# Recurrent products of the third and fourth LSTM with whole fp32 weights and states, and a new order of units

### What is the reference?

```python
x = x + gnn(layernorm(x), ...)       # below
x = x + ffn(layernorm(x), ...)

# gnn
h = relu(einsum('ts,bsh->bth', adj, x @ Wg0 + bg0))
h = relu(einsum('ts,bsh->bth', adj, h @ Wg1 + bg1))
for p in range(1, 5):
    nw = T // p
    wins = h[:, :nw * p, :].reshape(B * nw, p, H)
    last = lstm_last(Wih[p-1], Whh[p-1], bih[p-1], bhh[p-1], wins)
    h = h.at[:, arange(nw) * p + (p - 1), :].set(last.reshape(B, nw, H))

# one step of an LSTM, p steps in a window, h = c = 0 at first
g = x_t @ Wih.T + h @ Whh.T + bias
i, f, gg, o = split(g, 4)
c = sigmoid(f) * c + sigmoid(i) * tanh(gg)
h = sigmoid(o) * tanh(c)

# ffn
idx = argmax(x @ router_w.T + router_b)
out = relu(relu(x @ W1[idx] + b1[idx]) @ W2[idx] + b2[idx])
```

### What was edited?

The recurrent weights of the third and fourth LSTM are no longer split: one fp32 matmul per gate reads the loaded weight and the whole fp32 state in place of three fp32r matmuls. Their high and low parts are no longer made (`lw` numbers shift: lw1 and lw2 are now ih3 and ih4), and only the last step of a window writes a high and a low state, those that go back among the tokens. The order of units is new on all four engines.

```diff
--- before.py
+++ after.py
@@ -112,8 +112,8 @@
 
 
 LSTM_WEIGHTS = ["ih1", "ih2", "hh2", "ih3", "hh3", "ih4", "hh4"]
-SPLIT_WEIGHTS = ["ih1", "ih3", "hh3", "ih4", "hh4"]
-WHOLE_WEIGHTS = ["ih2", "hh2"]
+SPLIT_WEIGHTS = ["ih1", "ih3", "ih4"]
+WHOLE_WEIGHTS = ["ih2", "hh2", "hh3", "hh4"]
 
 
 NBLOCK = 4
@@ -157,24 +157,24 @@
 
 ORDER = {
     "PE":
-        "warm10 t0 gb wc t2 t1 u0 t3 u1 u2 y0 y1 y2 z0 u3 z2 z1 a0 a1 y3 X00 z3 X10 a2 a3 X20 X30 X40 X50 Et0 X41  "
-        "H41 Ex0 X51 El0 H51 Eo0 Ew00 Ew01 Eb00 Eb01 X60 Et1 Eb02 X61 H61 Eb03 Ex1 X62 El1 H62 Eq00 Eo1 Eq01 Eq02  "
-        "Eb10 X63 Eb11 X64 Et2 H64 Eb12 Eq03 X65 Ex2 H65 Eb13 El2 X66 H66 Eq10 Eo2 Eq11 Eq12 Eb20 Et3 Eq13 Eb21 Eq20  "
-        "Eb22 Ex3 Eq21 Eb23 El3 Ew31 Eq22 Ew30 Eo3 Eq23 Eb30 Eb31 Eb32 Eq30 Eb33 Eq31 Eq32 Eq33",
+        "warm10 t1 t0 wc t2 gb u1 u0 t3 u2 y1 y2 y0 z1 z2 z0 u3 a1 y3 a0 a2 z3 X00 X10 a3 X20 X30 X40 X50 Et0 X41 H41  "
+        "Ex0 X51 El0 H51 Eo0 Ew00 Eb00 Ew01 Eb01 Eq00 Eb02 X60 Et1 Eb03 X61 H61 Ex1 X62 El1 H62 Eq01 Eo1 Eq02 Eq03  "
+        "Eb10 X63 Et2 Eb11 X64 H64 Ex2 Eb12 X65 H65 X66 El2 Eb13 H66 Eo2 Eq10 Eq11 Eb20 Eq12 Et3 Eb21 Eb22 Eq13 Eb23  "
+        "Ex3 Eq20 Eq21 El3 Ew30 Eq22 Eq23 Eo3 Ew31 Eb30 Eb31 Eb32 Eb33 Eq30 Eq31 Eq32 Eq33",
     "ACT":
-        "load table t0 wc gb t1 t2 y0 t3 lw0 adj y1 y2 a0 ew0 ew1 a1 y3 ew2 G00 G10 a2 T00 T10 a3 lw1 G20 G30 T20  "
-        "T30 lw2 G40 hb0 T40 G50 eb hb1 T50 G41 Ex0 hb2 T41 hb3 lw3 G51 Eo0 T51 lw4 Em00 G60 T60 Em01 Em02 ew3 G61  "
-        "Ex1 T61 Em03 G62 Eo1 T62 Em10 G63 T63 G64 T64 Em11 Em12 Ex2 G65 Em13 T65 G66 Eo2 T66 Em20 Em21 Ex3 Em22  "
-        "Em23 Eo3 Em30 Em31 Em32 Em33",
+        "load table t1 wc t0 t2 gb y1 adj y2 t3 lw0 y0 a1 y3 a0 a2 ew0 ew1 G00 G10 a3 T00 T10 G20 G30 T20 T30 G40 ew2  "
+        "T40 hb0 G50 lw1 hb1 lw2 eb T50 Ex0 G41 T41 hb2 G51 Eo0 hb3 Em00 T51 Em01 ew3 Em02 G60 T60 G61 Em03 Ex1 T61  "
+        "G62 Eo1 T62 G63 T63 Em10 G64 Em11 T64 Ex2 G65 T65 Em12 G66 Eo2 Em13 T66 Em20 Em21 Em22 Ex3 Em23 Eo3 Em30  "
+        "Em31 Em32 Em33",
     "DVE":
-        "ls0 ls1 ls3 ls2 u0 u1 u2 z0 u3 z1 a0 z2 eb0 a1 eb1 eb2 z3 C00 C10 a2 K00 a3 K10 eb3 C20 C30 K20 K30 eb4 C40  "
-        "Es0 K40 C50 En0 b1 K50 C41 Ex0 K41 Ep0 Eg0 Ec0 Er0 Eh0 C51 L41 K51 L51 Em00 Es1 C60 K60 L60 Em01 En1 Em02  "
-        "C61 Ex1 K61 L61 Ep1 Eg1 Ec1 Er1 Eh1 C62 Em03 K62 L62 C63 Em10 K63 L63 Es2 C64 En2 K64 L64 Em11 Em12 Ex2 C65  "
-        "Ef0 Ep2 K65 L65 Eg2 Ec2 Er2 Eh2 C66 K66 L66 Em13 Es3 Ef1 Em20 En3 Em21 Ex3 Em22 Ep3 Eg3 Ec3 Er3 Eh3 Em23  "
-        "Ef2 Em30 Em31 Em32 Em33 Ef3",
+        "ls1 ls2 ls0 u1 ls3 u2 u0 z1 z2 z0 u3 a0 a1 eb0 eb1 z3 a2 C00 C10 a3 K00 K10 C20 C30 K20 K30 eb2 eb3 C40 Es0  "
+        "K40 C50 eb4 En0 K50 Ex0 C41 Ep0 Eg0 b1 Ec0 Er0 Eh0 K41 C51 Em00 L41 K51 L51 Em01 Es1 C60 Em02 K60 En1 C61  "
+        "Ex1 K61 Ep1 Eg1 Ec1 Er1 Em03 Eh1 C62 K62 L62 Ef0 C63 Es2 K63 En2 Em10 C64 Em11 K64 Ex2 C65 K65 Em12 Ep2 Eg2  "
+        "Ec2 Er2 Eh2 C66 K66 L66 Em13 Em20 Es3 Em21 En3 Ef1 Ex3 Em22 Em23 Ep3 Eg3 Ec3 Er3 Eh3 Ef2 Em30 Em31 Em32 Em33  "
+        "Ef3",
     "Pool":
-        "const0 lp0 lp1 const1 lp2 gbias lp3 mask lw0a lw0b ew0a ew0b ew1a ew1b ew2a ew2b e10 lw1a lw1b e20 e11 e12  "
-        "e13 lw2a lw2b p0 hb0 hb1 e21 hb2 e22 hb3 e23 e30 e31 lw3a lw3b p1 ew3a lw4a e4 ew3b lw4b p2 p3",
+        "const0 mask lp1 lp2 lp0 gbias const1 lp3 lw0a lw0b ew0a ew0b ew1a e10 e11 ew1b e20 e12 e13 ew2a p0 e21 hb0  "
+        "lw1a lw1b hb1 hb2 e22 e23 e30 hb3 e31 ew2b lw2a p1 lw2b ew3a ew3b e4 p2 p3",
 }
 
 
@@ -221,7 +221,7 @@
         adj_even_odd = sb("adj_even_odd", [P, KT * T])
         wc = sb("wc", [P, P])
         lw_hi, lw_lo = hi_lo("lw", [P, len(SPLIT_WEIGHTS), 4 * P])
-        lw_whole = sb("lw_whole", [P, 2, 4 * P])
+        lw_whole = sb("lw_whole", [P, len(WHOLE_WEIGHTS), 4 * P])
         ew_hi, ew_lo = hi_lo("ew", [P, 2 * E * HE])
         router = sb("router", [P, 2, E], F32R)
         ew_raw = sb("ew_raw", [P, 2 * E * HE + E])
@@ -242,7 +242,6 @@
         hin_hi, hin_lo = hi_lo("hin", [P, GB, T])
 
         hb_hi, hb_lo = hi_lo("hb", [P, T, GB])
-        hs_hi, hs_lo = hi_lo("hs", [P, 2, WIDEST])
         gact = sb("gact", [P, 4, 4, WIDEST])
 
         lw_raw = sb("lw_raw", [P, len(SPLIT_WEIGHTS), 4 * P])
@@ -594,7 +593,7 @@
             def high_states_there(i):
 
                 if i > 0:
-                    pe.wait_ge(h_hi_ready[REST], i)
+                    pe.wait_ge(h_hi_ready[REST], 1)
                     return
                 pe.wait_ge(hb_hi_even, GB)
                 for u in (PAIR0, PAIR1):
@@ -603,7 +602,7 @@
             def low_states_there(i):
 
                 if i > 0:
-                    pe.wait_ge(h_lo_ready[REST], i)
+                    pe.wait_ge(h_lo_ready[REST], 1)
                     return
                 pe.wait_ge(hb_lo_even, GB)
                 for u in (PAIR0, PAIR1):
@@ -673,17 +672,11 @@
 
                 k = REST
                 p, s = STREAMS[k][i]
-                w, N, u = SPLIT_WEIGHTS.index(f"hh{p}"), width(k, i), BUFFER[k]
-                pe.wait_ge(lw_lo_made, 2 * w + 2)
-                pe.wait_ge(h_hi_ready[k], i)
+                w, N, u = WHOLE_WEIGHTS.index(f"hh{p}"), width(k, i), BUFFER[k]
+                pe.wait_ge(lw_loaded[p - 1], 32)
+                pe.wait_ge(hf_ready[k], i)
                 for q in products_of(k, s):
-                    c = slice(q * P, q * P + P)
-                    nc.tensor.matmul(gate_ps(k, i, q), lw_hi[:, w, c], hs_hi[:, u // 2, 0:N], start=False, stop=False)
-                    nc.tensor.matmul(gate_ps(k, i, q), lw_lo[:, w, c], hs_hi[:, u // 2, 0:N], start=False, stop=False)
-                pe.wait_ge(h_lo_ready[k], i)
-                for q in products_of(k, s):
-                    c = slice(q * P, q * P + P)
-                    nc.tensor.matmul(gate_ps(k, i, q), lw_hi[:, w, c], hs_lo[:, u // 2, 0:N],
+                    nc.tensor.matmul(gate_ps(k, i, q), lw_whole[:, w, q * P:q * P + P], hf[:, u // 2, 0:N],
                                      start=False, stop=True).then_inc(gate_ready[k], 1)
 
             def to_rows(src):
@@ -1008,11 +1001,11 @@
                 if is_last(k, i):
                     s = STREAMS[k][i][1]
                     return h_final(k, i), lambda v: as_tokens(v, k), in_tokens(hb_hi, k, i, s), in_tokens(hb_lo, k, i, s)
-                return hf[:, u // 2, 0:N], lambda v: v, hs_hi[:, u // 2, 0:N], hs_lo[:, u // 2, 0:N]
+                return hf[:, u // 2, 0:N], lambda v: v, None, None
 
             def splits(k, i):
 
-                return k == REST or k >= PAIR0 and is_last(k, i)
+                return k >= PAIR0 and is_last(k, i)
 
             def new_h(k, i):
 
@@ -1036,7 +1029,7 @@
                     nc.vector.tensor_tensor(x2T[:, cols(NBLOCK - 1)], h_final(k, i), xT[:, cols(NBLOCK - 1)], ALU.add)\
                         .then_inc(x2T_ready[NBLOCK - 1], 1)
                     return
-                dve.wait_ge(h_hi_ready[k], i + 1 if k == REST else 1)
+                dve.wait_ge(h_hi_ready[k], 1)
                 whole, shaped, hi, lo = h_of_step(k, i)
                 lo_of(lo, shaped(whole), hi).then_inc(h_lo_ready[k], 1)
```

### What does the profiler show before the change?

The page is one execution under the profiler, slowest core; times in us unless marked ns, Lnnn a source line. Parts: engine busy times, 40 slices in busy tenths (PEclk is TensorE's granted clock), DMA queues, the critical chain, the costliest instruction groups (busy, mean ns, idle before and its releaser), DMA issues.

```text
span 90.5 us, 1758 instructions; the slowest of 8 cores (89.1 to 90.5 us)
## 1 busy us (share of the span) xinstructions
PE 83.3 (92%) x576; PEld 73.9 (82%) x576; DVE 62.4 (69%) x172; ACT 51.3 (57%) x125; POOL 35.4 (39%) x77
## 2 busy tenths in 40 slices
PE   4999999869949999889999999999999999999970
PEld 1358998668928888769999998999999989999960
DVE  1057635279975798995898895759998698484640
ACT  0514361499999996847785474547673622415410
POOL 7019990199997879057430006630000002000000
PEclk9999999999999999999999999999999999999999
DMA  0798998800000000000000000000001001000201
GB/s 0 186 340 184 325 304 300 295 33 0 0 4 7 0 0 0 0 0 7 0 0 0 0 0 0 7 0 0 0 0 58 0 11 58 0 0 0 65 0 58
DMA packets 2715, 5.07 MB, mean 56 GB/s; under 512 B 433, under 2 KB 1170, under 8 KB 2578
## 3 DMA queue, kind: packets, MB, share of 16 engines
q1 hardware_dynamic: 2416, 4.56, 16.5%
q10 hardware_dynamic: 290, 0.39, 1.5%
HBM read 4.43 MB, written 0.52 MB: 55 GB/s over the span
## 4 chain that ended last, share of the span: by engine, by line
PE 70%; DMA 14%; ACT 4%; SPq 3%; DVE 3%; issue 2%; DVEq 0%
DMA ew_raw<-in_expert_w 14%; PE bank L525 7%; PE bank L526 7%; PE bank L527 7%; PE bank L636 6%; PE bank L781 4%; PE bank L782 4%; PE bank L785 4%; PE bank L647 4%; PE bank L763 4%; PE bank L681 3%; PE bank L682 3%; PE bank L686 3%; PE bank L692 2%; PE bank L577 2%
## 5 line engine op out<-in xcount | busy, mean ns | idle before, releaser
L881 ACT ACTIVATE gact<-bank,gbias 128x256 f32<-128x256 f32 (+1 forms) x52 | 21.4, 493 | 10.8 <-PE bank L686 7.8
L901 ACT ACTIVATE hm_hi<-bank 128x512 fp32r<-128x512 f32 x16 | 9.2, 595 | 6.2 <-PE bank L527 5.5
L928 DVE SCALAR_TENSOR_TENSOR hm_lo<-bank,hm_hi 128x512 fp32r<-128x512 f32 x16 | 10.7, 685 | 1.6 <-ACT hm_hi L901 1.5
L449 POOL TENSOR_TENSOR x2T<-h_of_p,xT 128x64 f32<-128x64 f32 (+6 forms) x18 | 7.0, 413 | 12.2 <-DVE h_of_p L1029 12.2
L421 POOL TENSOR_TENSOR ve<-mv,eps 128x2 f32<-128x2 f32 x8 | 1.8, 227 | 20.6 <-DVE mv L937 20.6
L781 PE MATMUL bank<-hm_hi,ew_hi 128*128 128x256 f32 x32 | 8.9, 302 | 0.0
L525 PE MATMUL bank<-xn2T_hi,ew_hi 128*128 128x256 f32 x24 | 8.8, 365 | 0.0
L782 PE MATMUL bank<-hm_hi,ew_lo 128*128 128x256 f32 x32 | 8.2, 279 | 0.0
L887 ACT ACTIVATE tc<-cell 128x256 f32<-128x256 f32 (+1 forms) x15 | 6.4, 434 | 2.8 <-DVE cell L1003 2.1
L429 POOL TENSOR_TENSOR lw_lo<-lw_raw,lw_hi 128x256 fp32r<-128x256 f32 x10 | 7.9, 802 | 0.0
L636 PE MATMUL bank<-h_of_p,lw_whole 128*128 128x256 f32 x28 | 6.8, 382 | 1.2 <-DVE h_of_p L1029 1.2
(11 more groups left out here) (140 smaller groups left out, 240.1 us busy)
## 6 DMA issues: line engine op xcount, KB each, us to landing
lw_raw<-in_lstm_w SPq DMA_DIRECT2D x5, 256.0 KB, 11.5
ew_raw<-in_expert_w SPq DMA_DIRECT2D x1, 1040.0 KB, 12.8
x_nat<-in_x_nat SPq DMA_DIRECT2D x2, 256.0 KB, 4.8
lw_whole<-in_lstm_w SPq DMA_DIRECT2D x2, 256.0 KB, 7.4
xT<-in_xT SPq DMA_DIRECT2D x1, 512.0 KB, 9.3
out_x<-x_nat SPq DMA_DIRECT2D x4, 128.0 KB, 1.9
adj<-in_adjT ACTq DMA_DIRECT2D x1, 256.0 KB, 6.1
gw<-in_gnn_w ACTq DMA_DIRECT2D x1, 128.0 KB, 4.9
```

The costliest lines, as they stand in the source:

```text
L881: nc.scalar.activation(gact[:, BUFFER[k], q, 0:N], gate_ps(k, i, q), ACT.Tanh if q == G_ else ACT.Sigmoid, bias=gbias[:, b:b + 1]).then_in ...
L901: nc.scalar.activation(hm_hi[i % NHM][:, :], mid_bank(k, j)[:, :], ACT.Relu).then_inc(hm_hi_ready, 1)
L928: return nc.vector.scalar_tensor_tensor(out=dst, in0=src, scalar=0.0, in1=hi.bitcast(F32), op0=ALU.max, op1=ALU.subtract)
```

### How fast was the old version?

| | us |
|---|---|
| time, median of 3 (lowest to highest) | 92.03 (91.79 to 92.43) |
| span of the profiled execution, slowest core | 90.5 |
| span of the 8 cores | 89.1 to 90.5 |
| TensorE matmul busy | 83.3 (92%) |
| VectorE busy | 62.4 (69%) |
| ScalarE busy | 51.3 (57%) |
| GpSimd busy | 35.4 (39%) |

### Did it help?

Change in run time: +1.3%.

| | before | after |
|---|---|---|
| time, median of 4 (lowest to highest) | 91.91 us (91.64 to 92.43) | 93.11 us (92.96 to 93.38) |
| ratio of the times, 95% interval | | 1.0128 (1.0085 to 1.0170) |
| spans of the 8 cores, profiled execution | 89.1 to 90.5 us | 89.4 to 90.3 us |
| TensorE busy; its matmuls and weight loads | 83.3 us, 576 and 576 | 84.0 us, 556 and 556 |
| VectorE, ScalarE, GpSimd busy | 62.4, 51.3, 35.4 us | 56.6, 51.8, 31.3 us |

The account below looks back on a forecast made before the run. TensorE, busy without a gap from 39.54 to 87.50 us, was taken as the bound there. Terms 1.6 - 1.2 - 0.2 - 0.3 = -0.1, with 0.3 us allowed for small waits, gave 91.6 us, between 90.5 and 92.9.

Parts of the forecast that it names:

- -2.0 us of waits saved: TensorE waits the new order was to save: 1.2 (relus), 0.2 (X60), 0.3 (last first-LSTM state), 0.3 us (small waits).
- Every added pass counts: Five recurrent steps of third and fourth LSTM, TensorE gapless: fp32 adds 1.8 us, 1.6 with steps whose passes were already slower.
- The relus ahead of the cast win 1.2 us: ScalarE's cast waits for expert weights; with both relus ahead of it, TensorE's 1.19 us idle time goes.
- The wait for the last first-LSTM state shrinks by 0.3 us: TensorE's wait for the last first-LSTM state, whose weight split is gone: 0.3 us saved.
- The wait of the third LSTM's first input product (X60) shrinks by 0.2 us: 36.70 to 39.54 us, TensorE idle 0.6 us: new filling work before X60, given only 0.2 us.
- an allowance for small waits: Small waits hidden in the modelled busy time, allowed 0.3 us of saving.
- Nothing is won from VectorE: Behind 39.5 us, dropping two VectorE operations a step saves no time, as VectorE sets nothing there.
- The strongest way to slower: New order only moves the waits, added passes stand alone: 93.6 us; slower by over 1% given 0.23.

### Why was the prediction wrong?

The forecast was 91.6 us, between 90.5 and 92.9, as a sum of +1.6 us of matmuls and -2.0 us of waits saved; measured were 93.11 us for 91.91 before. Two steps failed: the new order gave 0.6 to 0.75 us and not 2.0, and 0.9 us came in behind the last instruction, where the sum had no term.

- **The main cause of the slower time: 0.9 of the 1.2 us lie behind the last instruction, with a late fetch of TensorE's instructions.** Inside the spans the dearer products (+1.2 us) and the new order (-0.6 to -0.75 us) nearly cancel, which leaves 0.4 to 0.6 us. The change also leaves TensorE 1,232 instructions in place of 1,272. Its fifth packet of 16 KB of instructions moved at about 85 us before, under running matmuls, and moves at 91.5 to 92.1 us after, when the last output has been stored, and the time lies 2.7 us above the longest span in place of 1.8. With 40 idle instructions added the packet moved at about 85 us again, the distance was 1.8 us at unchanged spans, and the changed kernel took 92.31 us for 91.95 before. That the end of the run waits for this packet is inferred from the two moving together. The forecast's sum knew only what lies within the spans; no step of it had the fetch. "Runtime: NRT & Kernel Launch", section "Instruction fetch mechanics", of the Trainium skill says that instructions are refilled in 16 KiB blocks of 256 and that crossing a block costs one tail-bump, "mostly hidden". The size agrees with the trace, and so does "hidden" before (a packet at 85 us, a distance of 1.8 us); the kernel after shows a case that is not hidden, at 0.9 us.
- **Every added pass counts, 1.6 us: right in size, but not every pass counted.** Measured were 1.54 us more in the five recurrent steps. With the products alone, in the old order, the last matmul started 1.2 us later (87.56 us for 86.36) and the kernel took 93.15 us, ratio 1.0121; some 0.3 us was won back on the way. A 256-column gate takes 0.43 us as one fp32 product and about 0.37 us as three fp32r passes; at 340 columns 0.57 and 0.47 us. "FP8 and Floating Point Precision", section "TensorE Precision Notes", of the Trainium skill gives four passes for true fp32; the trace agrees, with 0.43 us for the fp32 product of 256 columns and 0.11 us from one bf16 matmul of 256 columns to the next.
- **The relus ahead of the cast win 1.2 us: this term was mis-sized, and it is the largest part of the 2.0 us.** It was read from the slowest core of the profile, where a relu behind the cast of the expert weights kept TensorE waiting for 1.2 us. On the eight cores that wait was 0 to 1.2 us with a median of 0.45. The new order is free of it, but on four cores TensorE now waits 0.2 to 0.6 us for an input transfer instead. So the wait for the last state of the first LSTM ends, and the second LSTM's input product behind it (X50) starts, at 25.72 us for 25.85. The order up to there gave 0.1 us against before, and 0.3 against the products alone in the old order.
- **The wait for the last first-LSTM state shrinks by 0.3 us: wrong.** It is 1.3 us for 1.2.
- **The wait of the third LSTM's first input product (X60) shrinks by 0.2 us: right in kind, too small.** The wait was 0.5 us and is gone, as expert products of the first block now stand ahead of X60. From the last matmul's start, 87.56 us with the old order and 86.81 with the new (87.00 in a second execution), the order as a whole gave 0.6 to 0.75 us, not 2.0 (the last 0.3 us of that were an allowance for small waits, which nothing bore out).
- **Nothing is won from VectorE: right in time.** VectorE lost 5.8 us of work, and the products alone, with that relief, still cost 1.1 us. The new order leans on it, though: the same order with split products and ten more VectorE operations took 96.97 us, with new waits for VectorE; where those operations were put was chosen for the experiment.
- **The strongest way to slower was the passes alone, 93.6 us.** The time came out near it, but not for that reason: inside the spans the change costs 0.4 to 0.6 us, and the rest is the fetch.

Left open: why the fifth packet is late in the changed kernel and in one with the old order up to X50 and the new one behind it, and mostly on time with the products alone in the old order, at the same 1,232 instructions. Counted in instructions that TensorE had started when the fourth packet moved, the traces sort the cores: on the seven that had the fifth packet in time it was 968 to 984, and on the 23 that had it late 981 on one and 997 to 1,009 on the others. The fifth packet, when it was in time, came 228 to 242 instructions behind the fourth, and from 1,000 there are only 232 to the end. What places the fourth packet, and why on ten cores (seven of them in the kernel with the new order up to X50 and the old one behind it) no fifth packet shows at all, no run took apart.

### What carries over to other kernels?

Where TensorE is busy without a gap, price fp32 against three fp32r passes by columns, 0.43 for 0.37 us at 256 and 0.57 for 0.47 us at 340, and count saved work of other engines only where TensorE waits for it. Read a wait on all cores before putting it into a sum: the slowest core's 1.2 us had a median of 0.45. And compare the time with the longest span: where their distance changes between two kernels, look for an instruction packet behind the end, as forty instructions fewer of 1,272, in this order, went with 0.9 us more.

### What did the runs show of the hardware?

- The distance between a run's time and its longest span was 1.73 to 1.88 us in 13 runs of the kernel before. In profiled executions it was 1.78 to 1.85 us where the last packet on q8, TensorE's instructions, came 5 to 7 us before the end of the longest core, and 2.35 to 3.25 us where it came behind it.
- TensorE idle for 1.0 to 1.5 us early in the kernel, between 4.7 and 6.9 us, was followed by 3.5 to 5.5 us of matmuls at nearly twice their duration (a 256-column fp32 pair 1.06 for 0.60 us on core 1) and spans longer by 2 us (91.5 to 92.5 us for 89.2 to 89.8 on the other cores). The granted clock was 0.67 on one of the three cores and read 1.00 on the other two. With a warm-up up to 5.5 us, an idle time of 0.6 us at the same place had no such effect (0.60 us for the same pair).
